# v projected with the weights stationary and 512 tokens a matmul, then turned into token rows by four DMA transposes a head

**Trace summary.** The page is one execution under the profiler, slowest core; times in us unless marked ns, Lnnn a source line. Parts: engine busy times, 40 slices in busy tenths (PEclk is TensorE's granted clock), DMA queues, the critical chain, the costliest instruction groups (busy, mean ns, idle before and its releaser), DMA issues.

```text
span 6371.9 us, 87692 instructions; the slowest of 8 cores (6340.1 to 6371.9 us)
## 1 busy us (share of the span) xinstructions
PE 6281.6 (99%) x34752; PEld 3375.3 (53%) x34752; DVE 2015.7 (32%) x4244; ACT 957.5 (15%) x1464; POOL 314.3 (5%) x598
## 2 busy tenths in 40 slices
PE   6999999999999999999989999999999999999999
PEld 3566656665444444444546666666665444444444
DVE  4322332232244444000134343434441333332000
ACT  3111111111112111000012222222221111110000
POOL 0000000000000000000000000000000000000000
PEclk9999999999999999999999999999999999999999
DMA  8655665566566666777586565555556444445765
GB/s 188 105 102 93 101 104 100 94 104 103 88 114 119 104 115 123 146 139 139 104 100 109 103 109 105 108 106 106 109 103 112 102 80 80 80 78 104 138 134 116
DMA packets 503036, 695.31 MB, mean 109 GB/s; under 512 B 352624, under 2 KB 385520, under 8 KB 452720
## 3 DMA queue, kind: packets, MB, share of 16 engines
q0 software_dynamic: 85536, 437.29, 41.2%
q1 hardware_dynamic: 417104, 252.41, 17.8%
HBM read 975.87 MB, written 67.11 MB: 164 GB/s over the span
## 4 chain that ended last, share of the span: by engine, by line
PE 97%; DMA 2%; SPq 0%; ACT 0%; DVE 0%; issue 0%; DVEq 0%; ACTq 0%
PE psp L598 30%; PE psp L614 14%; PE psf L750 14%; PE psz L721 9%; PE psu L702 9%; PE psg L693 9%; PE pso L650 4%; PE psf L761 3%; PE pss L631 2%; PE pss L636 2%; DMA ptb<-pn 1%; DMA id_sb<-ident 0%; SPq L381 0%; DMA x_in<-x 0%; PE pss L634 0%; ACT xn L1026 0%
## 5 line engine op out<-in xcount | busy, mean ns | idle before, releaser
L598 PE MATMUL psp<-big,wr 128*128 128x512 bf16 x9216 | 2061.7, 380 | 7.6 <-DMA big<-xn 6.3
L598 PEld LDWEIGHTS psp<-big,wr 128*128 128x128 bf16 x9216 | 897.4, 98 | 1037.1 <-issue 16.4
L614 PE MATMUL psp<-wr,big 128*128 128x256 bf16 x8192 | 909.3, 273 | 0.0
L877 DVE TENSOR_SCALAR_CACHE_REDUCE sfb<-pss 128x512 f32<-128x512 f32 (+3 forms) x640 | 370.8, 609 | 1663.1 <-PE pss L636 1661.4
L614 PEld LDWEIGHTS psp<-wr,big 128*128 128x128 bf16 x8192 | 799.0, 98 | 97.1
L702 PE MATMUL psu<-kv,wr 128*128 128x512 bf16 x2752 | 622.0, 379 | 0.0
L693 PE MATMUL psg<-kv,wr 128*128 128x512 bf16 x2752 | 622.0, 379 | 0.0
L721 PE MATMUL psz<-act,u2r 128*128 128x512 bf16 x2752 | 621.4, 379 | 0.0
L938 DVE SCALAR_TENSOR_TENSOR act<-psu,b_sb,silu 128x1024 bf16<-128x1024 f32 x172 | 220.8, 1284 | 1136.5 <-PE psu L702 1136.5
L750 PE MATMUL psf<-big,wr 128*128 128x512 bf16 x2048 | 452.5, 379 | 0.0
L750 PE MATMUL psf<-ot,wr 128*128 128x512 bf16 x2048 | 452.3, 379 | 0.0
(11 more groups left out here) (54 smaller groups left out, 3011.3 us busy)
## 6 DMA issues: line engine op xcount, KB each, us to landing
wr<-wqkv POOLq DMA_DIRECT2D x192, 1024.0 KB, 10.3
wr<-v POOLq DMA_DIRECT2D x86, 1024.0 KB, 13.8
wr<-wo POOLq DMA_DIRECT2D x64, 1024.0 KB, 14.8
u2r<-u POOLq DMA_DIRECT2D x172, 256.0 KB, 10.5
x_in<-x SPq DMA_DIRECT2D x32, 1024.0 KB, 10.8
xres<-xt SPq DMA_DIRECT2D x64, 512.0 KB, 14.5
out<-outs SPq DMA_DIRECT2D x64, 512.0 KB, 6.5
osp<-ao SPq DMA_DIRECT2D x128, 128.0 KB, 1.8
```

Source lines behind the costliest of these rows:

```text
L598: ins = e.matmul(psp[:, p:p + 512], wr[:, w_at(W) + 128 * ic:w_at(W) + 128 * (ic + 1)], bigv[:, ic, 512 * c:512 * (c + 1)], start=(ic == 0 ...
L614: ins = e.matmul(psp[:, p:p + 256], bigv[:, ic, 128 * t:128 * (t + 1)], wr[:, o:o + 256], start=(ic == 0), stop=(ic == DC - 1))
L877: e.tensor_scalar(sfb[:, so:so + w], pss[:, (x % 3) * 512:(x % 3) * 512 + w], 0.0, None, op0=ALU.add, op1=ALU.max, accum_out=mx[:, (f % 2) ...
```

**Starting point.**

- time, lowest of the runs (us): 6370.18
- time of the profiled execution (us): 6373.39
- span of the profiled execution (us): 6371.9
- TensorE matmul busy: 6281.6 us, 99%
- VectorE busy: 2015.7 us, 32%
- ScalarE busy: 957.5 us, 15%
- share of the chain that ended last: PE 97%, DMA 2%
- of it the q, k and U1 products (L598): 30%
- of it the v projection (L614): 14%
- granted TensorE clock, cores 0 to 7: 0.997 to 1.000

**Task.**

```python
xn = _layernorm(x)
q = (xn @ wq.T).reshape(B, S, H, hd)          # H = 16, hd = 256
k = (xn @ wk.T).reshape(B, S, H, hd)
v = (xn @ wv.T).reshape(B, S, H, hd)
# rotary embedding on the first 64 of the 256 columns of q and k
aw = einsum('bhqd,bhkd->bhqk', q, k)
aw = softmax(where(causal, aw, MASKED_BIAS) / sqrt(hd))
attn = einsum('bhqk,bhkd->bhqd', aw, v).reshape(B, S, D) @ wo.T
P = xn @ U1                                   # rank 1024
gate, up = split(P @ V1 + b1)                 # 11008 each
ffn = ((silu(gate) * up) @ U2) @ V2 + b2
out = x + attn + ffn
```

**Patch.** v is projected by the same helper as q and k: weight tile stationary, 512 tokens moving, 4 groups of 32 matmuls a head where there were 8. The result comes out with v's channels on the partitions; ScalarE copies it into a new buffer `vt` with two slots. The sync engine then turns it into the token rows of `vN` by four DMA transposes a head (128 x 512 each), which stand in its program ahead of the head's `pn` transposes and behind the load of the next head's k and v (second half). In the first half the spill is split: k is stored behind the four transposes, v behind the third `pn` transpose. The scores of a head wait for q and k alone, and the first product with v waits for the four transposes. The weights of v are laid out on the host as those of q and k are.

```diff
-G_P = 16 * H
+G_P = 12 * H
...
+        vt = over(B0 + 14 * KB, "vt", [128, 2 * 2 * T])
...
-                def spill_kv(m):
-                    e.wait_ge(h.ev_act, 16 * (m + 1))
+                def turn_v(m):
+
+                    e.wait_ge(h.ev_act, 12 * (m + 1))
+                    if not hf and m >= 2:
+                        e.wait_ge(h.kv_ring.sem(m - 2), 2 * h.kv_ring.landed(m - 2))
+                    for d in range(2):
+                        for c in range(TCH):
+                            t = hf * NT + 4 * c
+                            e.dma_start_transpose(
+                                vN(m)[:, t:t + 4, 128 * d:128 * (d + 1)],
+                                vT(m)[:, d, 512 * c:512 * (c + 1)]
+                            ).then_inc(h.vt_ring.sem(m), 16)
+
+                def spill_k(m):
                     e.wait_ge(h.ev_rot, 8 * (m + 1))
                     e.dma_start(ksp_d[m, :, :, :], kT(m)[:, :, 0:T]
                                 ).then_inc(h.kv_ring.sem(m), 16)
+
+                def spill_v(m):
+                    e.wait_ge(h.vt_ring.sem(m), 4 * h.vt_ring.landed(m))
                     e.dma_start(vsp_d[m, :, :, :], vN(m)[:, 0:NT, :]
                                 ).then_inc(h.kv_ring.sem(m), 16)
...
-                        e.wait_ge(h.proj_mm, 16 * n + 1)
+                        e.wait_ge(h.proj_mm, 12 * n + 1)
                         load_kv(n)
+                    turn_v(m)
                     if not hf:
-                        spill_kv(m)
-                    for i in range(4):
+                        spill_k(m)
+                    for i in range(3):
                         turn(m, i)
+                    if not hf:
+                        spill_v(m)
+                    turn(m, 3)
                     store_o(m, 0)
...
-                def value_group(g, n, t):
-                    p = (g % NPB) * 512
-                    W = hf * W_ALL + 6 * n + 4
-                    if t == 0:
-                        e.wait_ge(w_ring.sem(W), w_ring.landed(W))
-                        e.wait_ge(w_ring.sem(W + 1), w_ring.landed(W + 1))
-                    bank_free(g)
-                    for ic in range(DC):
-                        o = w_at(W + ic // 16) + 256 * (ic % 16)
-                        ins = e.matmul(psp[:, p:p + 256], bigv[:, ic, 128 * t:128 * (t + 1)],
-                                       wr[:, o:o + 256], start=(ic == 0), stop=(ic == DC - 1))
-                    ins.then_inc(h.proj_mm, 1)
-
                 def scores(m, i, b):
...
-                        e.wait_ge(h.ev_act, 16 * (m + 1))
+                        e.wait_ge(h.ev_act, 12 * m + 8)
...
+                    if j == 0:
+                        e.wait_ge(h.vt_ring.sem(m), 4 * h.vt_ring.landed(m))
...
-                        if t < 16:
-                            w, c = qk_group(hf, n, t // 2)
-                            dense_half(16 * n + t // 2, 6 * n + w, c, t % 2)
-                        else:
-                            value_group(16 * n + t - 8, n, t - 16)
+                        w, c = qk_group(hf, n, t // 2)
+                        dense_half(12 * n + t // 2, 6 * n + w, c, t % 2)
...
-                    if g >= 8:
-                        e.activation(vN(n)[:, hf * NT + g - 8, :], psp[:, o:o + 256],
+                    w, c = qk_group(hf, n, g)
+                    if w >= 4:
+                        if n >= 2 and g == 8:
+                            e.wait_ge(h.vt_ring.sem(n - 2), 4 * h.vt_ring.landed(n - 2))
...
+                        e.activation(vT(n)[:, w - 4, 512 * c:512 * (c + 1)], psp[:, o:o + 512],
                                      AF.Copy).then_inc(h.ev_act, 1)
```

More of the change, by code:

```diff
@@ L98, in __init__ @@
         self.kv_ring = Ring(ctx, nc, f"kv{hf}_", 2)
+        self.vt_ring = Ring(ctx, nc, f"vt{hf}_", 2)
         self.g_mm = sem("g_mm")
@@ L127, in qk_group @@
 def qk_group(hf, n, g):
-    return (g % 4, g // 4) if tokens_first(hf, n) else (g // 2, g % 2)
+    return (g % 4, g // 4) if tokens_first(hf, n) and g < 8 else (g // 2, g % 2)
 def last_group(hf, w):
@@ L136, in last_group @@
     n, j = divmod(w, 6)
-    if j >= 4:
-        return 16 * n + 15
-    return 16 * n + (4 + j if tokens_first(hf, n) else 2 * j + 1)
+    return 12 * n + (4 + j if tokens_first(hf, n) and j < 4 else 2 * j + 1)
 def rot_groups(g):
-    return 8 * H if g >= G_P else 8 * (g // 16) + min(g % 16 + 1, 8)
+    return 8 * H if g >= G_P else 8 * (g // 12) + min(g % 12 + 1, 8)
 def tiles(hf, i):
@@ L299, in vN, with vT @@
             return (kv0, kv1)[n % 2][:, 2 * S:4 * S].rearrange("q (t d) -> q t d", d=HD)
+        def vT(n):
+            return vt[:, (n % 2) * 2 * T:(n % 2 + 1) * 2 * T].rearrange("q (c s) -> q c s", c=2)
         def qT(n):
@@ L840, in rotate @@
                 h = HS[hf]
-                G = 16 * n + g
+                G = 12 * n + g
                 w, c = qk_group(hf, n, g)
@@ L1046, in copy_group @@
                 def copy_group(G):
-                    n, g = G // 16, G % 16
+                    n, g = min(G // 12, H), G % 12
                     o = (G % NPB) * 512
@@ L1050, in copy_group @@
                     if n == H:
-                        e.activation(kv0v[:, g // 2, 512 * (g % 2):512 * (g % 2 + 1)],
+                        G -= G_P
+                        e.activation(kv0v[:, G // 2, 512 * (G % 2):512 * (G % 2 + 1)],
                                      psp[:, o:o + 512], AF.Copy).then_inc(h.ev_act, 1)
@@ L1055, in copy_group @@
                         e.wait_ge(h.kv_ring.sem(n - 2), 2 * h.kv_ring.landed(n - 2))
-                    if g >= 8:
-                        e.activation(vN(n)[:, hf * NT + g - 8, :], psp[:, o:o + 256],
+                    w, c = qk_group(hf, n, g)
+                    if w >= 4:
+                        if n >= 2 and g == 8:
+                            e.wait_ge(h.vt_ring.sem(n - 2), 4 * h.vt_ring.landed(n - 2))
+                        elif hf and n == 0 and g == 8:
+                            for oc in range(DC - NX, DC):
+                                e.wait_ge(HS[0].out_ring.sem(oc), HS[0].out_ring.landed(oc))
+                        e.activation(vT(n)[:, w - 4, 512 * c:512 * (c + 1)], psp[:, o:o + 512],
                                      AF.Copy).then_inc(h.ev_act, 1)
                         return
-                    w, c = qk_group(hf, n, g)
                     if w < 2:
@@ L1095, in copies @@
                 def copies(n, t):
[L1097 to L1105, removed]
+                    if t % 2 == 0 and (n or t):
+                        copy_group(12 * n + t // 2 - 1)
                 for n in range(H + 1):
@@ L1181, in make_inmaps @@
         tiles[:, 2 * j:2 * j + 2] = w.transpose(0, 1, 4, 3, 2).reshape(H, 2, 128, D)
-    w = f32(roles["wv"]).reshape(H, HD, 2, DC // 2, 128)
-    tiles[:, 4:6] = w.transpose(0, 2, 4, 3, 1).reshape(H, 2, 128, D)
+    w = f32(roles["wv"]).reshape(H, 2, 128, DC, 128)
+    tiles[:, 4:6] = w.transpose(0, 1, 4, 3, 2).reshape(H, 2, 128, D)
     base = {"wqkv": tiles.reshape(H * 6 * 128, D)}
```

**Outcome.** About level: a run takes 0.43% less time than it did.

The changed kernel is faster by 0.43%: the ratio to the kernel before is 0.9957, 95% interval 0.994 to 0.9974. The times compared are 6338.29, 6343.91 and 6348.13 us against 6370.18, 6377.68 and 6380.86 us before.

What follows compares the result with a forecast made beforehand. The prediction took TensorE to bound the kernel: about 9 us saved by v's matmuls, less 2 us of new waits, so 7 us off the profiled 6373.39 us gives 6366 us, range 6335 to 6415.

Steps and rivals of the forecast that it cites:

- TensorE's pace: v projection: 256 matmuls of 109 ns a head become 128 of 216 ns, 27.9 to 27.6 us, about 9 us saved.
- The step that failed: TensorE's chain, 97% of the one that ended last: only its pace or a new wait of TensorE moves the end.
- its one term for waits: Work added off TensorE: a few microseconds of new waits expected, 2 us taken off the saving.
- The new waits that it feared: Sync engine's queue, second half: four v transposes, about 8 us, put the first `pn` transpose's landing near 4085; just fits.
- TensorE's 97% of the chain: Whole kernel: TensorE carries 97% of the chain that ended last, so it bounds the kernel where the change acts.
- The strongest way to the other side: Transposes one after another, 18.4 us: VectorE stops some 9 us, 16 heads lose 144 us, about 6510 us; slower by over 2%: 0.07.

**Why the prediction was too cautious.**

The change made the kernel faster by 29 us on the chip where all was compared (6366.8 to 6337.8 us, means). The main cause, 19 of the 29 us, is one the prediction did not have: v's two weight tiles are now released one after the other, so the weight loads no longer go out in pairs at each head's start, and the stalls that made some cores up to 32 us late are mostly gone. The 19 us are the time less the span of the fastest core, which fell from 27.0 to 8.0 us; the other 10 are TensorE's. It is shown from both sides. With the loads bunched again and nothing else, the changed kernel took 6376.7 us, and its fastest core was still as fast as that of the changed kernel (6329.3 and 6329.9 us). With the loads spread and nothing else, the kernel before took 6351.0 instead of 6366.8 us.

- TensorE's pace. The prediction took 109 ns for 256 columns and 216 ns for 512 from the trace and got 9 us (10 us if nothing is rounded on the way). Measured: 10 us on the fastest core (6339.8 to 6329.9 us), and with v put back to 256 columns and nothing else, the fastest core was at 6338.7 to 6340.1 us again. The step held. The Trainium skill, "TensorE: Matmul & The Clock Gate", section "Back-to-back issue gap", gives the distance of isolated matmuls at the full clock as N / 2.4 + 2.5 ns for N columns; the trace agrees (109.1 ns and 215.8 ns measured, 109.2 and 215.8 by the page). For a stream in which each matmul has a weight load, which is the case here, the same section says that this rule gives too much at 512 columns and that about 131 ns were measured; this trace does not agree with that, its stream goes at 215.8 ns. By the rule for isolated matmuls the gain is 4096 matmuls times 2.5 ns, an estimate of 10 us: a fixed cost per matmul, paid for half as many.

- The step that failed. The prediction set out from "only a change in TensorE's pace, or a new wait of TensorE, moves the end", and so put the end of old waits at nothing; its one term for waits was 2 us of new ones, taken off the gain. Old waits went away instead, and they are the 19 us. On the fastest core no new wait shows: it gained the 10 us that the pace gives.

- The new waits that it feared. It put four v transposes, about 8 us, behind the landing of the load of v, 9.8 us, and ahead of the first softmax transpose, which would land some 16 us after it was ready, near 4085 us, and found that this just fitted, since VectorE would need the slot at 4086 us; in that trace it wrote the row at 4084.3, so the sum was about 1 us short of fitting. Measured near the start of the second half, the four transposes went out within 5.4 us right behind the issue of the load, without waiting for it to land, and the first softmax transpose landed 4.5 us after its issue. The queue was not the old queue plus four transposes either: the weight loads that ran beside it had moved. The loads of v landed in 6.3 us (median on the slowest core), with the loads bunched again in 8.8 us, and in 5.7 us in the kernel before with its loads spread.

- What was not looked at. The diff touches the rule that says when a weight slot is free: two lines on v that held both tiles to the head's last group went away. GpSimd's timeline of before showed the pair of loads, 2 MB at once after 30 us without one:

```profile
713.67 1.05 POOL L332 DMA_DIRECT2D wr<-wqkv  x2 [30.26 <-PE psp L614]
```

The prediction read TensorE's 97% of the chain as all that counts and did not ask which old waits might go: on the slowest core TensorE waited 24.8 us for VectorE, and VectorE 73.4 us for softmax transposes.

- One core read for eight. The time is the slowest core's. The three fastest cores of before stood at 6340.1 to 6342.1 us, the slowest at 6371.9; 30 us of the time lay in that gap, and a sum made from the pace of one core could not see it.

- The strongest way to the other side, in which the four transposes run one after another for 18.4 us and the kernel takes 6510 us, did not happen. But it was not idle: with the loads bunched again, the same v transposes took 14.0 us to issue in the head that stalled, and the slowest core was 47 us behind the fastest on average, where the kernel before, with its loads in pairs but without these transposes, had 27. So the four transposes seem cheap only because the same change spread the loads.

**What to carry to other kernels.**

Read the spans of all cores before the busy time of one: where the slowest is tens of microseconds behind the fastest, that gap is time a change can win or lose without touching the busiest engine. When a change alters which instruction reads a buffer last, list what its release lets start, and what else is in flight then: a load that is early enough can still hurt others by going out in a pair. If the gap is what you are after, moving two waits in the load queue of the kernel before got 16 of 29 us here, with no new layout and no new transposes.

**What the runs showed of the hardware.**

In a stall the transfers themselves take longer. In the kernel before, cores 6 and 7 in the 40 us of core 6's stall (stretch, PE busy, PEld, DVE, ACT, POOL, granted clock, share of the DMA engines, GB/s):

```profile
core 6: us, PE busy (x) PEld busy (x) DVE busy (x) ACT busy (x) POOL busy (x), PEclk, DMA share, GB/s
...
3197.00:3237.00 40.00, 25.16 (x121) 11.44 (x118) 9.63 (x26) 4.79 (x7) 1.06 (x2) 0.87 1.24 81
...
core 7: us, PE busy (x) PEld busy (x) DVE busy (x) ACT busy (x) POOL busy (x), PEclk, DMA share, GB/s
...
3197.00:3237.00 40.00, 40.00 (x205) 19.50 (x203) 23.79 (x63) 11.90 (x16) 1.58 (x3) 1.00 0.72 128
```

Core 6 moved fewer bytes (81 against 128 GB/s) in more engine time (1.24 against 0.72): each byte held the DMA engines about 2.7 times as long. The sync engine was held too: to issue the second softmax transpose of the stall took it 28.9 us, against 1.5 us at the median.

And it takes one core of a pair: counting 0 and 1, 2 and 3, 4 and 5, 6 and 7 as pairs, and a core as late that ended over 10 us behind the fastest, in 14 executions of the kernel before exactly one core was late in 44 of 56 pairs, both in 2, none in 10; with the loads bunched in the changed kernel exactly one in 27 of 32, both in 5. Other pairings show nothing of the kind (with 0 and 2, 1 and 3, and so on, exactly one in 26 of 56, both in 11, none in 19). With the loads spread it was one core in 64 in the kernel before, and one in 32 in the changed kernel.

A likely reading, not tried: both cores of a pair reach the head's start together and compete until one has fallen behind, after which their bunches no longer meet. The trace of the kernel before agrees with it, each core's times counted from its own start: cores 6 and 7 issued their pairs of loads 0.7 us apart (3182.54 and 3181.88) in the head in which 6 stalled and 29.8 us apart in every later head, and TensorE of core 6 never waited for VectorE again; the other three pairs of cores went from 3 to 5 us apart to 7 to 27 us and stayed there. But with the loads bunched in the changed kernel core 6 stalled again when it was already 24.5 us behind core 7, so the distance alone does not protect a core.

Just ahead of the stall, from 3182 to 3197 us, cores 6 and 7 moved 129 and 179 GB/s, 308 between them. The Trainium skill, "DMA: Bandwidth & Descriptors", section "Specifications", has two cores share an HBM stack of 716 GB/s, a figure that no run here tests. If 6 and 7 are two such cores, bandwidth by itself, at this mean, would not explain the stall. What held the packets up stays open.
